# Attention scores of even and odd heads on the upper and lower 64 rows of TensorE's array

## The edit

The queries are stored like the keys, two heads to a plane. A score matmul reads only the 64 partitions of its head and is placed on the upper or the lower half of the array's rows. The two copies of a query pair become one, and the memsets of the zero halves are gone. `scored` gives S1's heads within a group in another order: its heads alternate between even and odd at each step.

```diff
-        qp=([HEADS, SEQ], F32R),
+        qp=([PAIRS, SEQ], F32R),
...
+        def scored(s):
+            b, i = s[1], s[3]
+            pair, rest = divmod(i, 2 * items_of(b))
+            return 2 * pair + (rest + LEAD[is_cross(b)] + 1) % 2, rest // 2
+
+        def rows_of(h):
+            return slice(STACK * (h % 2), STACK * (h % 2) + STACK)
...
                 elif kind == "S1":
                     g, i = s[2], s[3]
-                    c, j = divmod(i, items)
+                    c, j = scored(s)
                     h = GH * g + c
+                    mine, pair = rows_of(h), h // 2
...
                     if cross:
-                        last = pe.matmul(out, qp[:, h, j * P:(j + 1) * P], kp[:, h // 2, :],
-                                         start=True, stop=True)
+                        last = pe.matmul(out, qp[mine, pair, j * P:(j + 1) * P], kp[mine, pair, :],
+                                         start=True, stop=True, tile_position=(mine.start, 0))
                     else:
                         for half in range(2):
...
-                            last = pe.matmul(out[:, at:at + SPAN], qp[:, h, t * P:(t + 1) * P],
-                                             kp[:, h // 2, keys:keys + SPAN], start=True, stop=True)
+                            last = pe.matmul(out[:, at:at + SPAN], qp[mine, pair, t * P:(t + 1) * P],
+                                             kp[mine, pair, keys:keys + SPAN], start=True, stop=True,
+                                             tile_position=(mine.start, 0))
...
                 elif kind == "S2":
...
                     if cross:
-                        last = pe.matmul(out, kp[:, h // 2, j * P:(j + 1) * P], qp[:, h, :],
-                                         start=True, stop=True)
+                        last = pe.matmul(out, kp[mine, pair, j * P:(j + 1) * P], qp[mine, pair, :],
+                                         start=True, stop=True, tile_position=(mine.start, 0))
...
                 elif kind == "FQ":
-                    act.activation(qp[0:64, 2 * i, :], bank[0:64, :], ACT.Copy)
-                    act.activation(qp[64:P, 2 * i + 1, :], bank[64:P, :], ACT.Copy).then_inc(act_took[kind], 1)
+                    act.activation(qp[:, i, :], bank, ACT.Copy).then_inc(act_took[kind], 1)
...
-                        rows_ = qp[STACK:P].rearrange("p (i two) n -> p i two n", two=2)[:, :, 0, :]
-                        dve.memset(rows_.bitcast(FP32), 0.0).then_inc(padded, 1)
...
-                pool.memset(qp[0:STACK].rearrange("p (i two) n -> p i two n", two=2)[:, :, 1, :].bitcast(FP32), 0.0)\
-                    .then_inc(padded, 1)
```

More of the change, by code:

```diff
@@ L513, in part @@
                     if s == ("FQ", 0, 0):
-                        pe.wait_ge(padded, 2)
+                        pe.wait_ge(padded, 1)
                         pe.wait_ge(consts_made, 1)
@@ L548, in part @@
                     g, i = s[2], s[3]
-                    c, j = divmod(i, items)
+                    c, j = scored(s)
                     h = GH * g + c
+                    mine, pair = rows_of(h), h // 2
                     if j == 0:
-                        wait_for(pe, act_took, "act_took", "FQ", b, h // 2)
-                        wait_for(pe, dve_took, "dve_took", "FK", b, h // 2)
+                        wait_for(pe, act_took, "act_took", "FQ", b, pair)
+                        wait_for(pe, dve_took, "dve_took", "FK", b, pair)
                     before = ring_before(s, 2)
@@ L586, in part @@
                             n = seen_by(t)
-                            last = pe.matmul(out[:, half * SPAN:half * SPAN + n], kp[:, h // 2, t * P:(t + 1) * P],
-                                             qp[:, h, t * P:t * P + n], start=True, stop=True)
+                            last = pe.matmul(out[:, half * SPAN:half * SPAN + n],
+                                             kp[mine, pair, t * P:(t + 1) * P],
+                                             qp[mine, pair, t * P:t * P + n], start=True, stop=True,
+                                             tile_position=(mine.start, 0))
                     last.then_inc(keyed_ready[kind], 1)
@@ L741, in part @@
                        .then_inc(split_done[kind], 1)
-                    if s == ("SP", 0, C - 1) and not cross:
-                        rows_ = qp[STACK:P].rearrange("p (i two) n -> p i two n", two=2)[:, :, 0, :]
-                        dve.memset(rows_.bitcast(FP32), 0.0).then_inc(padded, 1)
                 elif kind == "FK":
@@ L865, in _ @@
                     last.then_inc(band_edges, 1)
-                pool.memset(probs[:, :, SPAN + P:2 * SPAN], 0.0)
-                pool.memset(qp[0:STACK].rearrange("p (i two) n -> p i two n", two=2)[:, :, 1, :].bitcast(FP32), 0.0)\
-                    .then_inc(padded, 1)
+                pool.memset(probs[:, :, SPAN + P:2 * SPAN], 0.0).then_inc(padded, 1)
             def mask(s):
@@ L919, in part @@
                         row = STACK * (c % 2) + MAX_ROW
-                        sp.dma_start(qp[row:row + 2, GH * g + c, :].bitcast(FP32),
+                        sp.dma_start(qp[row:row + 2, (GH * g + c) // 2, :].bitcast(FP32),
                                      less_rows[2 * c:2 * c + 2, :].bitcast(FP32))\
```

## The program it belongs to

```python
q, k, v = proj(x, wq), proj(x, wk), proj(x, wv)        # self: keys qi-63 .. qi only
attn = softmax(where(band, q @ k.T / 4, min)); x = layernorm(x + (attn @ v) @ wo.T)
q, k = rotate(x @ W_q), rotate(ctx @ W_k)              # cross: all 512 keys
att = softmax(where(mask, q @ k.T / 4, -1e9)); x = layernorm(x + (att @ v) @ W_c)
x = layernorm(x + experts(x))                          # routed by argmax
```

## The kernel as it stood

| | |
|---|---|
| time, median of 3 | 1419.87 us (1419.86 to 1419.89) |
| profiled execution: its own time, its span | 1417.3 us, 1415.6 us |
| TensorE matmul busy, share of the span | 1296.2 us, 92% |
| VectorE busy | 1019.8 us, 72% |
| ScalarE busy | 762.8 us, 54% |
| GpSimd busy | 667.7 us, 47% |
| row maxima of cross items (VectorE) from 640 to 1020 us | 312, 685 ns each |
| score matmuls on the timeline from 899.88 to 911.67 us | 24, in six runs of four |

### Its profile

One profiled execution on the slowest core, in us unless ns is written; L12 is line 12 of the kernel. 1 busy time (PEld: TensorE's weight loads), 2 busy tenths in 40 slices (PEclk: granted clock), 3 DMA queues, 4 the chain that ended last, 5 costly groups with the idle time before them and its releaser, 6 DMA issues. The chain is left out here.

```text
span 1415.6 us, 27975 instructions
## 1 busy us (share of the span) xinstructions
PE 1296.2 (92%) x8637; PEld 938.4 (66%) x8638; DVE 1019.8 (72%) x3269; ACT 762.8 (54%) x1533; POOL 667.7 (47%) x1162
## 2 busy tenths in 40 slices
PE   5999999899688999999999999999639999999996
PEld 4788888788576666666666666655326666666664
DVE  6778888888688888888888888888243555555554
ACT  3667677667465777777777777777402112111110
POOL 5787888687887353544445353500011232222231
PEclk9999999999899999999999999999959999999998
DMA  1011011101101001010101010000186001000010
GB/s 59 18 58 33 22 44 47 33 18 63 54 17 59 4 19 44 17 46 17 47 17 47 17 46 18 17 17 17 46 306 210 29 28 33 28 29 28 27 33 6
DMA packets 42793, 60.73 MB, mean 43 GB/s; under 512 B 3917, under 2 KB 31183, under 8 KB 42672
## 3 DMA queue, kind: packets, MB, share of 16 engines
q1 hardware_dynamic: 38928, 49.89, 10.6%
q0 software_dynamic: 3744, 9.31, 2.1%
HBM read 45.56 MB, written 13.50 MB: 42 GB/s over the span
## 5 line engine op out<-in xcount | busy, mean ns | idle before, releaser
L669 ACT ACTIVATE probs<-att_s 128x512 f32<-128x512 f32 (+2 forms) x768 | 399.7, 550 | 177.5 <-PE att_s L581 68.5
L776 DVE TENSOR_REDUCE row_max<-att_s 128x1 f32<-128x512 f32 x512 | 336.2, 685 | 76.0 <-PE att_s L559 73.3
L581 PE MATMUL att_s<-qp,kp 128*128 128x512 f32 x512 | 221.1, 433 | 4.7 <-DMA qp<-less_rows 2.3
L559 PE MATMUL att_s<-kp,qp 128*128 128x512 f32 x512 | 207.9, 407 | 8.8 <-DVE row_max L776 8.7
L783 DVE CUSTOM_DVE_ANT_0 att_s<-att_s,band 128x192 f32<-128x192 f32 x512 | 171.0, 381 | 33.0 <-PE att_s L565 31.2
L611 PE MATMUL att_po<-probs,vx 128*17 128x512 f32 (+2 forms) x2048 | 182.6, 461 | 9.4 <-POOL probs L880 9.3
L581 PEld LDWEIGHTS att_s<-qp,kp 128*128 128x128 f32 x512 | 95.8, 188 | 88.2 <-ACT probs L669 66.5
L1170 ACT ACTIVATE moe_xT<-moe_x 128x256 f32<-128x256 f32 x39 | 15.0, 383 | 217.2 <-PE moe_x L1119 217.2
L1358 POOL DMA_INDIRECT moe_xg<-x_dram,moe_now x39 | 41.1, 1055 | 192.3 <-DVE moe_y L1300 189.1
L876 POOL TENSOR_SCALAR_AFFINE_SELECT probs<-probs 128x256 f32<-128x256 f32 x256 | 106.2, 415 | 46.8 <-ACT probs L669 45.1
L1158 PE MATMUL moe_d<-moe_wd,moe_hT 128*128 x468 | 117.6, 394 | 3.7 <-issue 3.7
(11 more groups left out here) (185 smaller groups left out, 2703.5 us busy)
## 6 DMA issues: line engine op xcount, KB each, us to landing
x_dram<-y SPq DMA_DIRECT2D x16, 512.0 KB, 2.9
moe_wg<-in_gate_w SPq DMA_DIRECT2D x8, 704.0 KB, 7.8
moe_wu<-in_up_w SPq DMA_DIRECT2D x8, 704.0 KB, 9.5
moe_wd<-in_down_w SPq DMA_DIRECT2D x8, 640.0 KB, 9.7
kv_raw<-in_xT SPq DMA_DIRECT2D x8, 512.0 KB, 3.7
qp<-less_rows SPq DMA_DIRECT2D x256, 4.0 KB
y<-in_x SPq DMA_DIRECT2D x8, 512.0 KB, 3.5
kv_raw<-in_ctxT SPq DMA_DIRECT2D x8, 512.0 KB, 4.9
```

The lines of the kernel that those rows point to most:

```text
L559: last = pe.matmul(out, qp[:, h, j * P:(j + 1) * P], kp[:, h // 2, :], start=True, stop=True)
L581: last = pe.matmul(out, kp[:, h // 2, j * P:(j + 1) * P], qp[:, h, :], start=True, stop=True)
L669: act.activation(out, in_, ACT.Exp, scale=SCALE).then_inc(probs_ready[kind], 1)
L776: dve.reduce_max(row_max[:, g % 2, c, j:j + 1], s1[:, i % 2, :], axis=AX.X)\
```

## Measured

The kernel now needs 3.6% more time.

The changed kernel took 1470.06 us (median of four executions, 1463.57 to 1480.17) beside 1419.86 us for the kernel before: a ratio of 1.036, 95% interval 1.030 to 1.043, slower by 50 us. The profiled execution took 1480.17 us with a span of 1478.5 us, the longest of the four.

The account below looks back on a forecast made before the run. TensorE was taken to bound the cross stage, busy 395 of 410 us. From 1420 us, 48 less (cross), 15 more (self) and 2 less (memsets) gave 1385 us, range 1345 to 1425.

Parts of the forecast that it names:

- the cross stage: Cross stage: 256 runs netting 0.25 us each, 64 us, of which VectorE's and ScalarE's waits keep a quarter: 48 us less.
- The cost of a change of tiling: At both ends of a run of score matmuls: about 0.1 us at each end, estimated from starts around PV.
- The overlap: Cross-stage score matmuls on upper and lower rows run side by side: four need two steps of 0.23 us, 0.46 us less.
- The count of long runs: Cross stage: 512 items make 256 runs of two items, four score matmuls each, for 64 us.
- Their limit: Cross stage: VectorE still needs about 0.94 of 1.22 us an item, so TensorE can give back up to 0.28 us.
- The self stage: Self stage: 0.11 us less from overlap against 0.2 us of changes, 23 us more, partly absorbed by idle TensorE: 15 us more.
- The strongest way to the other side: Row tiles don't overlap or each change drains a whole matmul; 0.1 us at two ends of some 500 runs: 1450 us; slower 0.19.
- The side terms: Dropped memsets give about 2 us at the start; one copy of qp helps ScalarE, which doesn't set the pace.

## Review

### Why the prediction was wrong

The forecast was a gain of 35 us, 1385 us. The time was 1470.06 us, 50 us slower than before.

**The main cause** is that the score matmuls run on half tiles among matmuls on the full array. With every score matmul on 128 rows and all the rest of the change kept the kernel took 1411.27 us, 59 us less. Two costs make up the 59 us: the changes of tiling, which eat the overlap, and a lower granted clock. At full clock the cross stage lost some 7 us where 48 us less was forecast, the self stage some 20 us where 15 was; the clock, which had no term, took the other 32 us or so.

**The cost of a change of tiling was mis-sized.** The prediction put about 0.1 us at each end of a run of scores (score matmuls one behind the other), 0.2 us a run, read before the change from the step into PV, the column-tiled multiplication by the values, and from one step behind it. With every score matmul on the upper half, so that nothing overlaps and the changes stay, one run of four took 1.82 us up to PV in place of 1.43 us with all scores on 128 rows, so the changes cost 0.39 us. Not one step is longer at each end but two: 0.20 us in place of 0.11 into the run, 0.34 in place of 0.23 behind the first matmul, 0.32 in place of 0.24 out of it, and 0.47 in place of 0.38 up to PV. The prediction had steps of both kinds in its rows, and yet charged only two of the four. The Trainium skill, "TensorEngine Tiling (Array Packing)", Key Properties, says that a change of tiling mode, unlike a change of tile, drains TensorE; the steps at the ends agree with it, and 0.39 us is what the two changes around this run cost. Around one added matmul of 64 columns the two changes cost 0.21 us at full clock (a self batch with 16 of them took 49.7 us on 64 rows, 46.4 us on 128), and 0.27 us by the whole times of 384 of them (1549.86 beside 1447.37 us), which have lost clock in them.

**The overlap was right.** The two kinds of score matmul, S2 and S1, start within 0.01 us of each other, and a run of four gains 0.48 us, where 0.46 was forecast. What remains is 0.09 us a run, not 0.25. Against the kernel with 128 rows, run by run in a cross batch at full clock (from the start ahead of a run to the second start behind it), the 23 runs of four gained 0.09 us on average as well. The gain lies mostly at the seam into PV: the six runs that end there gained 0.25 us, the six that begin behind it 0.08 us, the eleven with full-array matmuls on both sides nothing. A likely reason, not tested, is that PV's column tiles made that seam a change of tiling before, too.

**The count of long runs was wrong.** 256 runs of four were read from 12 us of timeline. In a whole cross batch at full clock the timeline has 42 runs, of which 23 hold four matmuls, 2 hold three, 13 two and 4 a single one. A run of one has nothing to overlap with and pays 0.35 us on average, a run of two 0.06 us. A cross batch at full clock therefore took 73.0 us in place of 72.2 us; the prediction had 6 us less, after a quarter of the gain was taken off for VectorE and ScalarE. Their limit never came into play.

**The self stage** was forecast as slower by 15 us: 23 us from half a step of overlap against two changes, less what TensorE's idle time absorbs. Two errors in it cancel, so that the size came out by luck. Both pairs of a run overlap there, not one, and the changes cost more than 0.2 us. At full clock a self batch took 47.6 us in place of 45.0 us, 21 us in eight.

**The clock was left out.** The granted clock averaged 0.92 in the profiled run in place of 0.96, with 233 us at half speed in place of 102. The batches at full clock are 2.5 us (self) and 0.9 us (cross) longer than those of the kernel with 128 rows and the new layout, 27 us in sixteen batches; of the 68 us between the two profiled runs some 41 us are then left for the clock. By the medians, 59 us, it is some 32 us. Both are remainders, not measured by themselves. Of the 41 us, 11 lie in the experts, which were not changed, and why stays open: the kernel with every score on one half took 430.2 us there at 0.93, as long as the kernel with 128 rows. Half tiles in the cross stage alone cost 28 us against the kernel before and left the self stage's clock as it was; half tiles in the self stage alone cost 35 us and left the cross batches at 1.00. Against the kernel with 128 rows that is 35 and 42 us, more than the 59 us of both together, so the clock's share can't be split by stage. What makes the clock fall is narrowed, not settled. The changes of tiling have a part in it: the 384 added matmuls on 64 rows, with all scores on 128 rows, had 144 us at half speed, the same ones on 128 rows 105 us. They are not all of it: the kernel with every score on one half has as many changes as the changed kernel (31 runs in a self and 42 in a cross batch, 584 in all), and yet had 557 us at half speed beside 233. No run had the half tiles without the changes.

**The strongest way to the other side** was named as an overlap that is missing, or a change that costs a whole matmul, with only the cost of the changes left: 1450 us. The sign came out, for another reason: the overlap is there, the two changes cost 0.39 us in place of 0.2, and the clock falls.

**The side terms.** Dropping the memsets was put at 2 us and the single query copy at nothing. With all scores on 128 rows the new layout, order and copy gained 6.7 us, and the first score maximum came at 26.5 us in place of 30.3 us.

### What to carry to other kernels

Tile matmuls on part of the rows only where they come in long runs: count, over a whole stage, how many stand between two matmuls of another tiling, and charge both ends of every run, here 0.2 to 0.4 us together, against 0.23 us saved by each pair of 512 columns. Here a run of four gained 0.09 us, a run of two lost 0.06 and a run of one 0.35. A step that is slow at the seam is often followed by another; read the starts up to the second matmul behind the seam. And look at the granted clock of a tiled variant before the overlap is booked as a gain, since here a batch of the same work took 76.8 us at 0.93 and 73.0 us at 1.00.

### What was unexpected

TensorE does not keep the order of starts across row tiles. In the self stage the program has both matmuls of S2 (L599), then both of S1 (L575) on the other half. The timeline of the kernel after:

```profile
301.72 0.35 PE L599 MATMUL att_s<-qp,kp 64*128 64x192 f32 x1
301.72 0.35 PE L575 MATMUL att_s<-kp,qp 64*128 64x192 f32 x1
301.91 0.24 PE L599 MATMUL att_s<-qp,kp 64*128 64x128 f32 x1
301.92 0.27 PE L575 MATMUL att_s<-kp,qp 64*128 64x192 f32 x1
```

The first S1 matmul starts with the first of S2, 0.19 us ahead of the second of S2, which precedes it in the program. The Trainium skill, "TensorE: Matmul & The Clock Gate", part 3, The mechanism, says that matmuls keep program order in start and end; these starts don't agree with it. So overlap does not need the tiles to alternate from one matmul to the next.

The granted clock fell though TensorE was hardly idle: in the changed kernel's cross batch at 0.93 its matmuls were busy for 76.76 of 76.80 us, beside 72.68 of 73.00 us in the next at 1.00. What it was busy with just before the fall is in the timeline:

```profile
685.94 0.50 PE L569 MATMUL att_s<-kp,qp 64*128 64x512 f32 x1
686.37 1.95 PE L554 MATMUL att_wk<-router_w,yT 128*128 128x8 f32 x16
688.25 0.49 PE L593 MATMUL att_s<-qp,kp 64*128 64x512 f32 x1
```

These are the router's 16 matmuls of 8 columns, and the clock was at half speed from 688.8 to 699.1 us. The falls at 613.8 and 839.0 us came behind the same 16 matmuls, each less than 1.5 us after the last of them. With the 384 small 64-row matmuls six falls came there, with the same ones on 128 rows none. Two more falls in the changed kernel's cross stage, at 559.1 and 996.0 us and 3.4 us long, came elsewhere. The kernel before has the router's matmuls in its cross batches too, and its cross stage stays at 1.00. So the router's matmuls alone don't bring the falls; which of the half tiles and the changes of tiling around them does is not shown.
